# Fillers moved to the first logits and the scores, rounding copies ahead of the bias sum, values group by group, in a fused transformer layer

### What is the reference?

```python
x = x + attn(moe(x, cond))              # moe: 8 experts of 64, 2 of them per token, and a shared one
                                        # attn: 16 heads of 8, softmax over the HEADS (axis=1)
x = x + ffn(cond2(x, mask, cond))       # cond2: LayerNorm, 16 heads of 64, causal, one null key and value
                                        # ffn: 8 experts of 256, 2 per token, looped twice
# cond2, cut
h = silu(ln(pos @ w0 + b0, g0)); h = silu(ln(h @ w1 + b1, g1)); h = h @ w2 + b2
bias = h[i - j + n - 1]                 # relative position bias for each head
q = l2norm(xn @ Wq) * q_scale; k = l2norm(xn @ Wk) * k_scale
sim = where(causal & mask, q @ k * 8 + bias, -max)
out = ln(softmax(sim) @ v @ Wout, g_out)
```

### Which lines change?

- The fillers behind the first logits are five and not four; `rel_center(0)` and `rel_spread(0)`, with ScalarE's and VectorE's steps of the same chain, move to later places. `rel_c` is one block of 32 columns, and the last product with it is done for each sequence block.
- ScalarE takes the exponentials of the first attention before the copy of the projection, VectorE its four rounding copies and the key's square before the bias sum.
- The values product of the first attention runs group by group, the first two groups after ScalarE's copy alone; the blocks of `bias_mm` move one place ahead.
- Three fillers come in around the scores; in the softmax behind them twelve fillers become nine, and four of the out-projection's centring products move there from an earlier place, their copy behind the first exponential.

```diff
@@ -53,7 +53,7 @@
 GU_BANKS = 3, 4, 5, 6, 7, 1, 3, 4
 HT_BANKS = 2, 5, 2, 5, 6
 
-WARM = {"start": 7, "gates": 4}
+WARM = {"start": 7, "gates": 5}
 
 
 def offsets(parts):
@@ -142,7 +142,7 @@
 
         one = nc.const_aps.tensor(1.0, (P, 1), F32)
         ones = nc.const_aps.tensor(1.0, (P, BANK), mybir.dt.bfloat16)
-        rel_a, rel_g, rel_b, rel_t, rel_c = *(sb(f"rel_{n}", [P, SEQ]) for n in "agbt"), sb("rel_c", [P, NB, SEQ])
+        rel_a, rel_g, rel_b, rel_t, rel_c = *(sb(f"rel_{n}", [P, SEQ]) for n in "agbt"), sb("rel_c", [P, SEQ])
         rel_u = sb("rel_u", [P, SEQ])
         rel_sq = sb("rel_sq", [SEQ, D])
         rel_stat = sb("rel_stat", [SEQ, 6])
...
@@ -308,8 +308,6 @@
             pe.wait_ge(s["cond"], 1)
             pe.matmul(ps[:, 0, 0:E], cond_sb[:].rearrange("p b k -> p (b k)"), early_at("wg", G),
                       start=False, stop=True).then_inc(s["logits"], 1)
-            pe.wait_ge(s["made"], 3)
-            rel_center(0)
             warm(WARM["gates"], 7)
             pe.wait_ge(d["gates"], 16)
             for half in range(2):
@@ -318,12 +316,13 @@
                     mm = pe.matmul(ps[:, 4 + half, i * P:(i + 1) * P], gates_sb[:, u * P:(u + 1) * P], xT, start=True, stop=True)
                 mm.then_inc(s["gate_mm"], 1)
             pe.matmul(ps[:, 3, 0:P], gates_sb[:, GATE:], xT, start=True, stop=True).then_inc(s["gate_mm"], 1)
-            rel_spread(0)
+            pe.wait_ge(s["made"], 3)
             pe.wait_ge(s["rt_w"], 1)
             for u in range(PAIRS):
                 mm = pe.transpose(ps[:, 6, u * P:(u + 1) * P],
                                   w_wide[:, 2 * u:2 * u + 2, :].rearrange("p e m -> p (e m)"), ident[:])
             mm.then_inc(s["spread_mm"], 1)
+            rel_center(0)
             pe.wait_ge(d["ups"], 16)
             pe.matmul(ps[:, 0, P:2 * P], ups_sb[:, GATE:], xT, start=True, stop=True).then_inc(s["up_mm"], 1)
             for half in range(2):
@@ -339,6 +338,7 @@
                 pe.wait_ge(s["h_up"], (1, 2, 2, 3, 3)[n])
                 mm = pe.matmul(ps[:, 0, 0:P], downs_sb[:, u, :], hT_a[:, u, :], start=(n == 0), stop=(n == PAIRS))
             mm.then_inc(s["yT_mm"], 1)
+            rel_spread(0)
 
             pe.wait_ge(d["wqkv"], 16)
             pe.wait_ge(s["yT"], 1)
@@ -354,7 +354,7 @@
             mm.then_inc(s["vb_mm"], 1)
             pe.wait_ge(s["rel_silu"], 1)
             pe.wait_ge(d["main"], 16)
-            pe.matmul(ps[:, 1, 0:SEQ], main_at("rel_w1"), rel_c[:, 0, :], start=True, stop=True).then_inc(s["rel_in_mm"], 1)
+            pe.matmul(ps[:, 1, 0:SEQ], main_at("rel_w1"), rel_c[:], start=True, stop=True).then_inc(s["rel_in_mm"], 1)
             pe.wait_ge(s["qT_b"], 1)
             for b in range(NB):
                 pe.wait_ge(s["kj"], b // 2 + 1)
@@ -383,10 +383,13 @@
             rel_spread(1)
             pe.wait_ge(d["woutT"], 16)
             pe.wait_ge(s["b_sub"], 2)
-            wout_center(0, 6)
+            wout_center(0, 4)
+            pe.wait_ge(s["rel_pre"], 2)
+            pe.matmul(ps[:, 1, 0:CH], pair_at("last_row"), pair_at("b2"), start=True, stop=False)
             pe.wait_ge(s["rel_silu_late"], 1)
-            pe.matmul(ps[:, 1, 0:CH], rel_c[:].rearrange("p b k -> p (b k)"), main_at("rel_w2"), start=True, stop=False)
-            pe.matmul(ps[:, 1, 0:CH], pair_at("last_row"), pair_at("b2"), start=False, stop=True).then_inc(s["rel_h_mm"], 1)
+            for b in range(NB):
+                mm = pe.matmul(ps[b * SEQ:(b + 1) * SEQ, 1, 0:CH], rel_c[:], main_at("rel_w2"), start=False, stop=True)
+            mm.then_inc(s["rel_h_mm"], 1)
 
             def bias_mm(first, last):
 
@@ -405,28 +408,27 @@
                 mm = pe.transpose(ps[:, 4 + g // 2, g % 2 * P:(g % 2 + 1) * P], prob[:, g * P:(g + 1) * P], ident[:])
                 if g % 2:
                     mm.then_inc(s["pTb_mm"], 1)
-            wout_center(6, HP)
-            pe.wait_ge(s["pT_b"], 2)
+            pe.wait_ge(s["rel_bd"], 1)
+            bias_mm(0, 3)
             pe.wait_ge(s["v_b"], 1)
-            for b in range(NB):
-                for g in range(AG):
+            for g in range(AG):
+                pe.wait_ge(s[("pT_b", "pT_b_high")[g // 2]], 1)
+                for b in range(NB):
                     mm = pe.matmul(ps[g * 32:(g + 1) * 32, 2, b * SEQ:(b + 1) * SEQ],
                                    v_b[:, b, g, :, :].rearrange("p j d -> p (j d)"),
                                    pT_b[:, g, b * SEQ:(b + 1) * SEQ], start=True, stop=True)
             mm.then_inc(s["ob_mm"], 1)
-            pe.wait_ge(s["rel_bd"], 1)
-            bias_mm(0, 3)
+            bias_mm(3, 6)
 
             pe.wait_ge(s["oT_b"], 1)
             pe.matmul(ps[:, 0, 0:P], wproj_c[:], oT_b[:], start=False, stop=True).then_inc(s["xcT_mm"], 1)
             pe.matmul(ps[:, 3, 0:D], oT_b[:], wproj_c[:], start=False, stop=True).then_inc(s["xc_mm"], 1)
-            bias_mm(3, 6)
+            bias_mm(6, SEQ // NB).then_inc(s["bias_mm"], 1)
 
             pe.wait_ge(s["xgT"], 1)
             pe.matmul(ps[:, 4, 0:2 * CD], xgT[:], att_at("wkv"), start=True, stop=True).then_inc(s["kv_mm"], 1)
-            bias_mm(6, SEQ // NB).then_inc(s["bias_mm"], 1)
             pe.wait_ge(d["wq"], 16)
-            pe.wait_ge(s["wout_c"], 2)
+            pe.wait_ge(s["wout_c"], 1)
             for hp in range(HP):
                 mm = pe.matmul(ps[:, 5 + hp // 4, hp % 4 * P:(hp % 4 + 1) * P], wq_sb[:, hp, :], xgT[:], start=True, stop=True)
                 if hp % 4 == 3:
@@ -472,10 +474,12 @@
             pe.wait_ge(s["kd"], 1)
             pe.transpose(ps[:, 7, 0:P], kd[:].rearrange("p a d -> p (a d)"), ident[:]).then_inc(s["kdT_mm"], 1)
             query_squares(0)
+            pe.wait_ge(s["xc_read"], 1)
+            warm(2, 3)
             pe.wait_ge(s["kTb"], 2)
             pe.wait_ge(s["kTb_null"], 2)
-            pe.wait_ge(s["xc_read"], 1)
             scores(0)
+            warm(1, 3)
             pe.wait_ge(s["v_c"], 1)
             query_squares(1)
             scores(1)
@@ -484,10 +488,9 @@
             pe.matmul(ps[:, 1, 0:D], oT_b[:], att_at("wproj"), start=True, stop=False)
             pe.matmul(ps[:, 1, 0:D], pair_at("last_row"), pair_at("b_proj_row"), start=False, stop=True).then_inc(s["xb_mm"], 1)
 
-            pe.wait_ge(s["c_sub"], 1)
-            warm(2, 6)
+            wout_center(4, HP)
             pe.wait_ge(s["c_scaled"], 2)
-            warm(2, 6)
+            warm(1, 6)
             pe.wait_ge(s["c_biased"], 2)
             warm(2, 6)
             pe.wait_ge(s["c_sum"], 1)
@@ -496,6 +499,7 @@
             warm(2, 6)
             pe.wait_ge(s["c_sub"], 2)
             warm(2, 6)
+            pe.wait_ge(s["wout_c"], 2)
             values(0)
             pe.wait_ge(s["c_sum"], 2)
             warm(1, 2)
@@ -638,13 +642,12 @@
                 act.wait_ge(s["rel_pre"], n + 1)
                 act.activation(rel_t[:], rel_b[:], ACT.Tanh).then_inc(s["rel_tanh"], 1)
 
-            rel_squares(0)
             for half in range(2):
                 act.wait_ge(s["gate_mm"], half + 1)
                 copy(gate_s[:, 2 * half:2 * half + 2, :].rearrange("p u t -> p (u t)"), ps[:, 4 + half, 0:2 * P]).then_inc(s["gate_s"], 1)
             act.wait_ge(s["gate_mm"], 3)
             copy(gate_s[:, PAIRS, :], ps[:, 3, 0:P]).then_inc(s["gate_s"], 1)
-            rel_tanh(0)
+            rel_squares(0)
             act.wait_ge(s["rows_mm"], 1)
             copy(rows_sb[:], ps[:, 3, 0:ROW_W]).then_inc(s["rows"], 1)
             act.wait_ge(s["rows"], 1)
@@ -652,6 +655,7 @@
 
             act.wait_ge(s["yT_mm"], 1)
             copy(yT[:], ps[:, 0, 0:P]).then_inc(s["yT"], 1)
+            rel_tanh(0)
             act.wait_ge(s["qk_mm"], 2)
             copy(qT_b[:], ps[:, 3, 0:P]).then_inc(s["qT_b"], 1)
             act.wait_ge(s["vb_mm"], 1)
@@ -659,19 +663,22 @@
             act.wait_ge(s["rel_in_mm"], 1)
             act.activation(rel_a[:], ps[:, 1, 0:SEQ], ACT.Identity, bias=early_at("b1")).then_inc(s["rel_a_late"], 1)
             rel_squares(1)
-            act.wait_ge(s["wc_mm"], 1)
-            copy(wproj_c[:], ps[:, 2, 0:D]).then_inc(s["wproj_c"], 1)
 
             for i, v in enumerate(KEY_HALVES):
                 act.wait_ge(s["b_sub"], i + 1)
                 act.activation(b_prob[:, :, v], b_prob[:, :, v], ACT.Exp).then_inc(s["b_exp"], 1)
             rel_tanh(1)
             act.preload_act_table_set(LOG_SET)
+            act.wait_ge(s["wc_mm"], 1)
+            copy(wproj_c[:], ps[:, 2, 0:D]).then_inc(s["wproj_c"], 1)
             act.wait_ge(s["pTb_mm"], 1)
             copy(pT_b[:, 0:2, :].rearrange("p g t -> p (g t)"), ps[:, 4, 0:2 * P]).then_inc(s["pT_b"], 1)
-            for c in range(2):
+
+            def wout_copy(c):
                 act.wait_ge(s["wc_mm"], c + 2)
                 copy(wout_c[:, 4 * c:4 * c + 4, :].rearrange("p c n -> p (c n)"), ps[:, 6 + c, :]).then_inc(s["wout_c"], 1)
+
+            wout_copy(0)
 
```

(26 more changed lines are left out.)

### Where does the old version spend its time?

One profiled execution on the slowest core, in us unless ns is written; L12 is line 12 of the kernel. 1 busy time (PEld: TensorE's weight loads), 2 busy tenths in 40 slices (PEclk: granted clock), 3 DMA queues, 4 the chain that ended last, 5 costly groups with the idle time before them and its releaser, 6 DMA issues.

```text
span 68.2 us, 1654 instructions; the slowest of 8 cores (65.5 to 68.2 us)
## 1 busy us (share of the span) xinstructions
PE 60.6 (89%) x628; PEld 46.1 (68%) x630; DVE 39.7 (58%) x128; ACT 34.0 (50%) x92; POOL 22.7 (33%) x51
## 2 busy tenths in 40 slices
PE   5999999979699999559899897999999799999960
PEld 2355689857588888446332466887899688789940
DVE  0017328525795535999990054779993067999420
ACT  5204042324875566398520459296952429695300
POOL 5430530035447818980798000660000050000000
PEclk9999999999999999995555999999999999999999
DMA  0888999999998100000000000000000000000001
GB/s 0 236 79 204 301 336 327 297 323 304 341 312 312 82 10 0 5 5 10 0 0 0 0 10 0 0 0 0 0 0 0 0 0 5 0 10 0 0 0 38
DMA packets 2172, 6.05 MB, mean 89 GB/s; under 512 B 370, under 2 KB 1140, under 8 KB 1780
## 3 DMA queue, kind: packets, MB, share of 16 engines
q1 hardware_dynamic: 2164, 5.94, 28.8%
HBM read 5.88 MB, written 0.07 MB: 87 GB/s over the span
## 4 chain that ended last, share of the span: by engine, by line
PE 82%; issue 4%; ACT 4%; DVE 4%; POOL 2%; ACTq 0%
PE ps L288 15%; PE ps L552 11%; PE ps L517 6%; PE ps L520 6%; PE ps L523 5%; PE ps L536 4%; PE ps L469 4%; PE ps L318 3%; PE ps L371 2%; PE ps L340 2%; PE ps L295 1%; PE ps L460 1%; PE ps L294 1%; PE ps L332 1%; PE ps L396 1%
## 5 line engine op out<-in xcount | busy, mean ns | idle before, releaser
L288 PE MATMUL ps<-const-bfloat16-1.0 128*128 128x512 bf16 x24 | 10.8, 613 | 1.2 <-PEq L1210 0.8
L737 ACT ACTIVATE tanh_f<-ps,st_half_t 128x256 f32<-128x256 f32 x16 | 7.1, 469 | 1.6 <-PE ps L523 1.0
L793 POOL TENSOR_TENSOR w_lo<-w_sb,w_hi 128x512 fp32r<-128x512 f32 x6 | 7.8, 1329 | 0.0
L288 PEld LDWEIGHTS ps<-const-bfloat16-1.0 128*128 128x128 bf16 x26 | 3.6, 148 | 5.9 <-issue 5.7
L517 PE MATMUL ps<-w_hi,nT_hi 128*128 128x512 f32 x16 | 6.7, 416 | 0.9 <-ACT nT_hi L619 0.9
L1132 DVE SCALAR_TENSOR_TENSOR h_f<-ps,rt_w,a_f 128x256 f32<-128x256 f32 x16 | 6.9, 473 | 0.0
L520 PE MATMUL ps<-w_lo,nT_hi 128*128 128x512 f32 x16 | 6.4, 402 | 0.0
L856 POOL TENSOR_TENSOR st_half_t<-st_ms,power 128x1 f32<-128x1 f32 x2 | 1.1, 550 | 15.4 <-DVE st_ms L1115 9.5
L523 PE MATMUL ps<-w_hi,nT_lo 128*128 128x512 f32 x16 | 5.9, 391 | 0.0
L1127 DVE SCALAR_TENSOR_TENSOR a_f<-tanh_f,ps 128x256 f32<-128x256 f32 x16 | 5.9, 410 | 0.0
L619 ACT ACTIVATE hT_f<-ps 128x512 f32<-128x512 f32 (+1 forms) x8 | 4.4, 544 | 2.6 <-PE ps L536 1.6
(11 more groups left out here) (224 smaller groups left out, 129.3 us busy)
## 6 DMA issues: line engine op xcount, KB each, us to landing
w_sb<-in_w SPq DMA_DIRECT2D x3, 1024.0 KB, 13.7
woutT_sb<-in_w_outT SPq DMA_DIRECT2D x1, 512.0 KB, 8.2
wq_sb<-in_w_q SPq DMA_DIRECT2D x1, 512.0 KB, 9.5
gates_sb<-in_gates SPq DMA_DIRECT2D x1, 320.0 KB, 2.8
ups_sb<-in_ups SPq DMA_DIRECT2D x1, 320.0 KB, 6.0
downs_sb<-in_downs SPq DMA_DIRECT2D x1, 320.0 KB, 6.1
wqkv_sb<-in_w_qkv SPq DMA_DIRECT2D x1, 192.0 KB, 6.3
att_sb<-in_att SPq DMA_DIRECT2D x1, 192.0 KB, 6.6
```

The costliest lines, as they stand in the source:

```text
L288: pe.matmul(ps[:, bank, :], ones[:, 0:P], ones, start=True, stop=True)
L737: act.activation(tanh_f[:, e, :], ps[:, GU_BANKS[e], 0:F], ACT.Tanh, scale=st[l]["half_t"][:]).then_inc(s["tanh_f"], 1)
L793: pool.tensor_tensor(w13_lo[:, e, :], w13_sb[:, e, :], w13_hi[:, e, :].bitcast(F32), ALU.subtract).then_inc(s["w13_lo"], 1)
```

### What were the times without the change?

| | |
|---|---|
| three runs | 69.42, 69.84, 69.85 us, median 69.84 |
| the profiled execution | 69.94 us; span of the slowest core 68.2 us |
| spans of the 8 cores | 65.5 to 68.2 us, mean granted clock 0.946 to 0.950 on each |
| busy, share of the span | PE 89%, PEld 68%, DVE 58%, ACT 50%, POOL 33% |
| chain that ended last | PE 82%, of it fillers (L288) 15%; issue 4%, ACT 4%, DVE 4%, POOL 2% |

### Faster or slower?

Run time went down by 7.0%.

| | before | after |
|---|---|---|
| device time, median | 69.81 us (69.42 to 69.85) | 64.87 us (64.43 to 65.12) |
| ratio, 95% interval | | 0.930 (0.923 to 0.936) |
| span of the slowest core in the profiled execution | 68.2 us (core 6) | 63.2 us (core 5) |
| span of the fastest core | 65.5 us | 61.7 us |
| mean granted clock of the cores | 0.946 to 0.950 | 0.996 to 1.000 |

The kernel became 7% faster, 4.9 us. Medians and counts of cores are over all executions; the ratios with an interval leave out executions more than 1.5% above the fastest of the same kernel.

The account below looks back on a forecast made before the run. TensorE at its low clock was taken to bound the stage around scores and values; 3.7, 1.3 and 0.3 us make 5.3, less 0.6 for new waits, so 69.84 - 4.7 = 65.1 us; predicted 65.2, between 64.0 and 68.2.

Parts of the forecast that it names:

- The forecast that the clock would hold: Around the scores: three fillers fill the thin stretch of 27.30 to 30.70, so the granted clock no longer falls to 0.50.
- TensorE reaching the values late: First values product: starts at 37.72 where 34.02 was possible; 3.7 us gained if the clock holds.
- the 0.6 us taken off for new waits: Deduction for out-projection centring in the softmax, one more ScalarE copy, and oT copies between both values products.
- The rival: Thin stretch: clock falls again, four half-pace centring products outcost three fillers; 70.0 us; within 1% had 0.12.
- the keys' copy and the softmax chain behind it: Ahead of the scores: with all four copies in VectorE's earlier idle time, both come 1.3 us sooner.
- the first stage, put at 0.3 us: First stage: a fifth filler comes in and the centring products return later; 0.3 us gained.

### Why was the prediction right in the sum, and where a step missed?

- The main cause: TensorE's clock no longer falls around the causal attention's scores. Before, 116 of 120 cores fell to the low level there (on most of them some 6.8 us at 1.2 GHz, estimated from span and mean clock), after 0 of 32. From the first attention's projection product to the end the cores took 45.1 to 45.3 us before and 41.1 to 41.4 after, 4.1 of the 5.0 us by which the slowest cores differ. What a fall costs was read with VectorE's old order put back and the three fillers taken out: this way took 41.8 us on the core that kept its clock and 44.9 to 45.0 on those that fell fully, 3.1 us. The forecast that the clock would hold was right. The stretch ahead of the fall was thin, as it said (busy 1.77 of 3.40 us), and filling it ended the fall on nearly all cores; but with it thin 14 of 40 cores kept their clock, so what decides on a single core stays open.
- What fills it is either of two parts. With VectorE's old order put back but the three fillers kept, no core of 32 fell (65.59 us); with the fillers taken out but the new order kept, 3 of 32 (65.27 us); with both undone 26 of 40, and 68.66 us. The forecast named both and did not see that one is nearly enough.
- 3.7 us were counted for TensorE reaching the values late. The lateness went from 3.63 to 0.77 us, which gives 2.86; nine fillers and four centring products still hold TensorE, and the 0.6 us taken off for new waits covers most of the difference. The rival (the clock falls, and the four centring products at half pace eat the gain, 70.0 us) did not come, since the clock held. Its mechanism is real: with both parts undone the cores that fell fully were late by 3.8 to 4.0 us, more than before the change.
- 1.3 us were counted for the keys' copy and the softmax chain behind it, by VectorE's earlier rounding copies. The size was right: from the projection product the scores come 1.12 us sooner, and from the scores the turned probabilities another 0.37. The reason was half of it: with VectorE's old order put back some 0.7 us of this is lost (41.1 to 41.4 against 41.8 to 41.9 us to the end) and the rest stays.
- The step that missed is the first stage, put at 0.3 us. In the slowest cores it was 2.16 us: the gate products started 1.41 us earlier, since the two centring products no longer took 1.13 us ahead of them, and ran at the full pace (0.89 us in the chain, before 1.71). The term was read from one core, the slowest. In the same execution before, three of eight cores ran the gates in 1.05 to 1.16 us (by the timeline) and ended at 65.5 to 65.9 us, and the other five in 1.54 to 1.92 us and ended at 67.4 to 68.2 us. The time is that of the slowest core, so such a core sets it when there is one. The kernel before had a core of 67.4 us or more in all of its fifteen executions; in the changed kernel's traced execution all eight ran the gates in 1.05 to 1.16 us.
- What the first stage brings is not the full 2.16 us on top of the rest. Changed alone, it takes 69.9 to 68.16 us. With its fillers and centring products put back, the changed kernel goes from 64.87 to 65.23 only, within the spread of both, and its best execution is 64.01: this order is about 0.7 us shorter on a core whose clock rises early (keys' product at 11.17 to 11.56 against 11.90 to 12.61 us). It is not the whole old first stage, which has 11.76 to 12.12 us on such cores.
- The second thing not foreseen took part of that away: from the keys' product to the projection the slowest core became 1.28 us slower, by a pause of TensorE of 1.35 us in the middle of the values product of the first attention, with no semaphore between the two products. On the one core of that execution without it the stretch took 8.22 us, against 8.49 before and 9.77 on the slowest. What causes the pause is open. In the softmax, ScalarE's copy of the out-projection and two rounding copies also hold the second exponential, for which VectorE waits 0.86 us.
- So the sum (65.1 us for a measured 64.87) is right in part by luck: the first stage was counted 1.9 us too small and the pause, with a stretch 1.28 us longer, not at all, and these nearly cancel.

The Trainium skill, "TensorE: Matmul & The Clock Gate", section "What's actually happening", says that the slow state is the default and that activity releases it, and that the hardware's timing does not restart with the kernel, so that the same kernel starts with a different number of slow products from run to run. The traces fit this across cores: the same gate products took 1.05 us on one core and 1.54 us on another of one execution.

### What carries over to other kernels?

Where the granted clock falls in the middle of a kernel, look at what TensorE did in the stretch ahead of it, not in the stretch that is slow. Here two waits stood in it, 0.83 us for a copy of VectorE and 0.80 us for a square of ScalarE, and three fillers alone ended the fall while VectorE's earlier copies alone nearly did. On eight cores read every core's span and clock before sizing a term: a stage that is slow on a random few sets the time almost always. And when a step is moved so that the clock rises earlier, look at the cores that rise early anyway: on these the keys' product started about 0.7 us sooner with the two centring products left ahead of the gates and only the rest of their chain moved.

### What did the runs show of the hardware?

- The rise of TensorE's clock at the start differs between cores running the same program in one execution: the gate products took 1.05 to 1.92 us in the kernel before, and its keys' product started at 11.76 us on one core and 14.48 on another. The granted clock's row reads 1.00 in both cases; only the products' durations tell.
- The falls came in two sizes: spans of the kernel before are about 64.2 us at a mean clock of 0.973 and 65.5 at 0.948 (cores with a late rise aside). In the traces a full fall cost 3.1 us and a half 1.5.
- TensorE can pause with nothing to wait for that the profile shows: 0.18 to 1.35 us behind the same product on seven of eight cores, with another place (inside the scores, 0.21 to 1.03 us) on seven of eight in the kernel whose first stage was put back in part. The Trainium skill, "Runtime: NRT & Kernel Launch", section "Instruction fetch mechanics", says that an engine's instructions are fetched in blocks by a DMA queue of its own while it runs, mostly hidden. The profile shows such a queue (q8, five packets, 0.08 MB); that the pauses are its blocks coming late would fit, and no run here shows it.
